# Parameter loads moved under an earlier stage, loads placed between stores, a causal mask moved to GpSimd and three weights to VectorE, in a two-layer transformer on one Trainium2 core

## The chip, the cores and the metric

The kernel runs as one program on one core of a Trainium2 chip. The metric is the device time of one execution in microseconds (us); lower is better. Five engines run beside each other in that core: TensorE (PE, with weight loads as PEld), VectorE (DVE), ScalarE (ACT), GpSimd (POOL) and SyncE (SP), which here only issues DMA transfers. Each engine executes its own list of instructions in order, and the lists are tied together by semaphores that are written out by hand.

## The reference

The input x has 4 sequences of 512 tokens with 128 features; a context has 4 sequences of 32 tokens. Six blocks follow each other, each on a layer norm of x, each added to x:

```python
x = x + hyena(ln(x))                   # gated long convolution
x = x + cross_attention(ln(x), ctx)    # 16 heads of 8, two sets of 32 keys, then two layer norms
x = x + decoder_block(ln(x))           # rms norm, rope, grouped attention, then mixture of experts, top 2
x = x + hyperbolic_attention(ln(x))
x = x + memory_attention(ln(x), ctx)
x = x + mixture(ln(x))                 # top 1
```

Two of them matter here. The grouped attention has 16 query heads in 4 groups; each group shares one key and value head, and a query sees only keys that are not later than itself:

```python
scores = jnp.einsum('bghsd,bgtd->bghst', Q, K) / jnp.sqrt(jnp.float32(D_K))
mask = jnp.triu(jnp.full((S, S), -1000000000.0, dtype=scores.dtype), k=1)
attn = jax.nn.softmax(scores + mask, axis=-1)
out = jnp.einsum('bghst,bgtd->bghsd', attn, V)
```

The hyperbolic attention weighs keys by exp(-arccosh(1 + u)), with u a ratio of squared distances. The kernel has two forms of that weight; the one that matters here ("form 0") is 1 / (1 + 2 s), with s a sum that GpSimd finishes.

## The kernel before

The stages run one after the other; each is one or more blocks, a block ends when all five engines have ended their lists, and only then the next block begins. Within a block the engines overlap.

**Convolution** (`hyena`). A layer norm block (SP issues the stage's loads there, last at line 475), then one block of matrix work. SP has nothing to do in that second block.

**Cross attention** (in `grouped_attention`, line 1827, and `cross_attention`, line 740). The block of the second layer norm ("ln2") also has SP issue 31 parameter loads: 23 of the class `CrossParams` (line 737) and 8 of the grouped attention (lines 1859 to 1863). The next block starts with a transposition of the context on PE (line 785), then the projections. In that block POOL (`beside`) builds the rotary table (line 1904), adds a bias to x (line 1908) and clears q and k (lines 1910, 1911); DVE first converts the causal mask, the identity and Wq (`casts`, lines 1889 to 1892), then spreads the keys over the heads (`spread_keys`, line 874), and goes through 32 pairs of heads: scores on PE, a maximum on DVE (line 898), an exponential on ACT. Scores have a ring of three buffers.

**Preparation of the queries** (`prepare_queries`, line 923). Layer norms, rotation and projection. Six results ("items": queries of four sequences, keys of the first, keys of the others) are split into three bf16 parts and stored to DRAM by SP, because the attention needs them in another layout. SP stores items 0 and 1, waits until they have landed, issues the loads of all four groups of the first sequence (`q_load`, lines 1871 and 1874, six DMAs for a group), stores items 2 to 5, and waits until all have landed. ACT computes in between the residual that the attention is added to (`normalise_x` into xn, line 1095).

**Grouped attention** (block "ga2"). 16 steps, one for a sequence and group. In a step PE goes through 16 units, four heads for each of four key tiles c. A unit has two parts: `max_scores` for the step after next (lines 2029 to 2032), whose maxima DVE takes (line 2145), and `attend` for this step (lines 2053 to 2056), whose exponentials ACT takes (line 2124). Both have a ring of three buffers. In `attend` the causal mask is a matmul of its own:

```python
if c < CH - 1:
    pe.matmul(psB[:, m % 3, P * c + P:SEQ], keys, queries[:, P * c + P:SEQ], start=True, stop=True)
out = psB[:, m % 3, P * c:P * c + P]
pe.matmul(out, ident_bf[:, :], mask_bf[:, 1, :], start=True, stop=False)
pe.matmul(out, keys, queries[:, P * c:P * c + P], start=False, stop=True).then_inc(b_scores, 1)
```

The product with the values (`values`, line 2067) for key tile 0, 1 and 2 comes after units 7, 11 and 15, that for tile 3 right behind; each waits for the four exponentials of its tile (`b_exp`). POOL copies the values of a step beside a column of ones (lines 2005, 2010) and is idle otherwise. SP writes the maxima back as extra rows of q (`put_maxima`) and loads the next sequence.

**Hyperbolic attention** (block "hb"). 128 units in 16 steps. DVE forms ratios (lines 2790, 2798, 2807), ACT takes roots (lines 2593 to 2600), POOL adds (line 2777), ACT takes logarithms (`logs`, lines 2609, 2611) and exponentials (`weights`, line 2616), each over a quad of four units (128x4096), and PE applies the weights to the values (line 2542) in four parts, of which parts c = 0 and 2 of the last steps use form 0. The loops of all engines are written over a common counter n; DVE has its last ratio at n = 128, then `last_sums` (line 2813, the sums of the last quad of form 1), then for each step `copy_out` (line 2819) and `output` (lines 2824, 2827), which PE's next step waits for.

## Time and profile before

| | us |
|---|---|
| median of 3 runs | 1341.55 (1337.5 to 1345.44) |
| the profiled execution, its own time | 1343.36 |
| its span, first to last instruction | 1341.5 |

| stage | from, to | length | PE busy | DVE busy | ACT busy | POOL busy | granted PE clock |
|---|---|---|---|---|---|---|---|
| convolution | 0 to 104.6 | 104.6 | 78.47 | 68.07 | 26.80 | 0.19 | 0.93 |
| ln2 and the loads of parameters | 104.6 to 120 | 15.4 | 4.79 | 9.44 | 4.87 | 0.00 | 0.51 |
| cross attention | 120 to 179 | 59.0 | 49.43 | 36.47 | 30.38 | 17.44 | 0.93 |
| preparation | 179 to 250.2 | 71.2 | 30.62 | 47.72 | 42.57 | 0.00 | 0.65 |

All times are in us from the first instruction. Busy time of an engine is the time in which at least one of its instructions runs; the clock is a share of TensorE's full speed. The rows quoted further below come from four views: the busy time of each engine in a window; the timeline, which lists instructions in order of time with start, length and, in brackets, how long the engine sat idle before and what released it ("x16" are 16 merged instructions); the groups by line and shape with busy time and mean length; and the same groups restricted to one engine.

### The profile page before, as it was taken

What the parts mean: (1) busy time and instruction counts of PE and PEld (TensorE: products, weight loads), DVE (VectorE), ACT (ScalarE), POOL (GpSimd) and SP (SyncE); (2) the same over time, 40 slices, a digit from 0 to 9 for tenths busy, and PEclk for the clock granted to TensorE, in tenths of its full rate; (3) what the DMA queues carried; (4) which work ended last, traced back from release to release, by engine and by line L of the source; (5) the groups of instructions that cost most, each with busy time, mean ns of one, the idle gap of its engine ahead of it and who ended that gap; (6) DMA issues with size and microseconds to landing.
All of it is one profiled execution on the core that took longest, in us unless ns stands there. A gap on an engine that the chain in (4) does not pass through costs nothing. (4 is left out here: it accounts for less than half of the span.)

```text
span 1341.5 us, 17636 instructions
## 1 busy us (share of the span) xinstructions
PE 966.3 (72%) x5609; PEld 498.9 (37%) x5609; DVE 916.7 (68%) x2002; ACT 778.7 (58%) x1011; POOL 535.9 (40%) x426
## 2 busy tenths in 40 slices
PE   5885955599998529995566776788888774445475
PEld 2452342366665429995210011111111111144365
DVE  5676677578884454444889899989999996165301
ACT  4302667156666313442434999999999999621121
POOL 0003100000000025652256888878887887000363
PEclk9986986589999659998665566655556665755587
DMA  4002000222110126673143000010000100021244
GB/s 148 0 0 47 0 1 27 78 61 72 37 36 2 40 80 213 202 209 127 41 148 94 29 24 23 25 42 29 23 24 28 43 1 0 0 66 37 79 124 132
DMA packets 60939, 80.26 MB, mean 60 GB/s; under 512 B 15089, under 2 KB 38061, under 8 KB 60593
## 3 DMA queue, kind: packets, MB, share of 16 engines
q1 hardware_dynamic: 51856, 67.34, 16.8%
q0 software_dynamic: 3968, 8.13, 2.0%
q10 hardware_dynamic: 5024, 3.67, 0.9%
q8 instruction: 47, 0.77, 0.2%
q14 instruction: 44, 0.35, 0.1%
HBM read 63.57 MB, written 15.34 MB: 59 GB/s over the span
## 5 line engine op out<-in xcount | busy, mean ns | idle before, releaser
L2777 POOL TENSOR_TENSOR hb_t<-hb_t,hb_r 128x512 f32<-128x512 f32 x248 | 363.5, 1503 | 68.1 <-ACT hb_r L2593 66.6
L2790 DVE TENSOR_SCALAR hb_dpos<-hb_psR 128x1024 f32<-128x1024 f32 x128 | 155.8, 1217 | 17.1 <-PE hb_psR L2520 12.2
L2542 PE MATMUL hb_psO<-hb_t,ha_va 128*9 128x512 f32 x512 | 111.1, 967 | 70.7 <-ACT hb_t L2616 70.7
L2798 DVE SCALAR_TENSOR_TENSOR hb_t<-hb_psR,hb_dpos 128x1024 f32<-128x1024 f32 x128 | 155.1, 1212 | 0.4 <-PE hb_psR L2529 0.4
L2529 PE MATMUL hb_psR<-ha_q,ha_k 20*128 20x512 bf16 x256 | 119.6, 564 | 47.4 <-DVE hb_dpos L2790 47.3
L2124 ACT ACTIVATE ga_att<-ga_psB 128x512 f32<-128x512 f32 (+3 forms) x256 | 102.1, 453 | 72.5 <-PE ga_psB L2056 67.8
L2145 DVE TENSOR_REDUCE ga_nm<-ga_psA 128x1 f32<-128x128 f32 (+3 forms) x256 | 114.4, 485 | 37.4 <-PE ga_psA L2032 33.9
L2520 PE MATMUL hb_psR<-ha_q,ha_k 78*128 78x512 bf16 x256 | 120.3, 569 | 9.4 <-DVE hb_t L2798 4.1
L2616 ACT ACTIVATE hb_t<-hb_t 128x4096 f32<-128x4096 f32 x32 | 113.8, 3602 | 0.0
L2807 DVE SCALAR_TENSOR_TENSOR hb_r<-hb_t 128x1024 f32<-128x1024 f32 x64 | 102.7, 1604 | 0.0
L1711 DVE SCALAR_TENSOR_TENSOR m2x_e_hT<-m2x_e_psG,m2x_e_bias,m2x_e_act_out 128x128 f32<-128x128 f32 x156 | 43.9, 344 | 62.8 <-remote 42.1
L1596 POOL DMA_INDIRECT m2x_e_xt<-m2x_tokens,m2x_source x39 | 37.8, 970 | 101.7 <-POOLq L1379 74.2
L1596 POOL DMA_INDIRECT m1x_e_xt<-m1x_tokens,m1x_source x23 | 22.2, 967 | 134.4 <-POOLq L1379 120.3
L2031 PE MATMUL ga_psA<-ga_mask_bf,ga_ident_bf 128*128 128x128 bf16 x256 | 59.8, 235 | 15.5 <-PEq L989 14.4
L2529 PEld LDWEIGHTS hb_psR<-ha_q,ha_k 20*128 20x128 bf16 x256 | 15.5, 102 | 147.2 <-DVE hb_dpos L2790 126.1
L1680 ACT ACTIVATE m2x_e_act_out<-m2x_e_psU,m2x_e_bias 128x128 f32<-128x128 f32 x156 | 44.7, 371 | 42.6 <-PE m2x_e_psU L1631 24.0
L2593 ACT ACTIVATE hb_r<-hb_r 128x4096 f32<-128x4096 f32 x16 | 57.9, 3617 | 15.9 <-DVE hb_r L2807 15.8
L2520 PEld LDWEIGHTS hb_psR<-ha_q,ha_k 78*128 78x128 bf16 x256 | 19.0, 112 | 126.6 <-DVE hb_t L2798 62.4
L2599 ACT ACTIVATE hb_r<-hb_t 128x4096 f32<-128x4096 f32 x16 | 57.6, 3602 | 4.1 <-DVE hb_t L2798 4.1
L2032 PE MATMUL ga_psA<-ga_k,ga_q 72*128 72x128 bf16 x256 | 59.7, 235 | 0.0
L2611 ACT ACTIVATE hb_t<-hb_t,ha_one 128x4096 f32<-128x4096 f32 x16 | 59.4, 3710 | 0.2
L2600 ACT ACTIVATE hb_t<-hb_t,ha_one 128x4096 f32<-128x4096 f32 x16 | 59.1, 3694 | 0.0
(477 smaller groups left out, 2141.9 us busy)
## 6 DMA issues: line engine op xcount, KB each, us to landing
m2x_e_w<-in_L_ffn_W_dram SPq DMA_DIRECT2D x78, 256.0 KB
m1x_e_w<-in_L_ffn_W_dram SPq DMA_DIRECT2D x23, 256.0 KB
ga_q<-qx SPq DMA_DIRECT2D x48, 96.0 KB
ha_q<-hqx SPq DMA_DIRECT2D x48, 96.0 KB
ha_k<-hkx SPq DMA_DIRECT2D x48, 96.0 KB
hy_fwd<-in_const_fwd_dram SPq DMA_DIRECT2D x1, 2048.0 KB
f_down<-in_L_ffn_W_dram ACTq DMA_DIRECT2D x4, 512.0 KB, 4.8
hsx<-hp_aparts SPq DMA_DIRECT2D x6, 288.0 KB, 4.0
```

Source lines behind the costliest of these rows:

```text
L1596: pool.indirect_dma_start(out=xt[:, t % XR, :], out_offset=None, in_=ex.tokens, in_offset=bass.IndirectOffsetOnAxis(ap=source[:, t:t + 1], ...
L2031: pe.matmul(out, ident_bf[:, :], mask_bf[:, 0, :], start=True, stop=False)
L2124: act.activation(att[:, g % 2, c, i, P * c:SEQ], psB[:, m % 3, P * c:SEQ], ACT.Exp, scale=SCALE).then_inc(b_exp, 1)
L2145: dve.tensor_reduce(nm[:, g % 2, i, c:c + 1], psA[:, (16 * it + n) % 3, 0:P * c + P], AX.X, ALU.max, negate=True).then_inc(a_max, 1)
L2520: mm = pe.matmul(psR[:, dist_slot(n), i, :], k[0:ROWS, it % 2, i0 + i, P * c:P * c + P], q[0:ROWS, it % 2, i0 + i, :], start=True, stop=True)
L2529: mm = pe.matmul(psR[:, side_slot(n), i, :], k[SIDE:SIDE + SROWS, it % 2, i0 + i, P * c:P * c + P], q[SIDE:SIDE + SROWS, it % 2, i0 + i, : ...
L2542: mm = pe.matmul(psO[32 * i:32 * i + VW, :], va[:, CH * (it // G) + c, HPG * (it % G) + i, :], t[:, (2 * it + form) % T_QUADS, 2 * half + ...
L2616: act.activation(tt, tt, ACT.Exp, scale=(-1.0, -2.0)[form]).then_inc(w_ready, 1)
L2777: half_sum = pool.tensor_tensor(tt, tt, rr, ALU.add)
L2790: dve.tensor_scalar(dpos[:, n % 2, :], psR[:, dist_slot(n), :, :].rearrange("p i t -> p (i t)"), 0.0, None, ALU.max).then_inc(dpos_ready, 1)
L2798: dve.scalar_tensor_tensor(out=unit(t, n), in0=psR[:, side_slot(n), :, :].rearrange("p i t -> p (i t)"), scalar=CAP, in1=dpos[:, n % 2, :] ...
L2807: dve.scalar_tensor_tensor(out=unit(r, n), in0=tt, scalar=1.0, in1=tt, op0=ALU.add, op1=ALU.mult).then_inc(m_ready, 1)
```

## The change

It has five parts.

1. The 31 parameter loads of both attentions are issued by SP in the second block of the convolution; their tiles live in an outer stage. The ln2 block has no SP list any more.
2. `casts` moves on DVE from the start of the cross attention to the end of its second sequence (b = 1, last pair).
3. In the preparation, SP issues the loads of groups 0, 1 and 2 one by one ahead of the stores of items 2, 3 and 4; the load of group 3 and the wait for the stores go to the start of SP's list in ga2. The residual into xn leaves ACT and becomes 16 instructions of POOL in ga2, one at the end of each step.
4. In `attend`, for c < 3, the mask matmul goes and the two others become one. Instead POOL sets the weights of later keys to zero after the exponentials (`affine_select` over 128x4x128), and `values` waits for that (`cut`).
5. In hb, one quarter of form 0's weights of step 14 and half of those of step 15 are taken from ACT and computed by DVE as 2 s + 1 and a reciprocal.

The diff, cut to its core:

```diff
@@ hyena
         with st.block() as block:
+            block.sync(ahead)
...
@@ cross_attention
                 ch.link(dve.memset(vn[:, :, :, :], 0.0))
-                casts(dve, ch)
                 dve.wait_ge(params, 16 * NPAR)
...
                         if b + 2 < BATCH:
                             spread_keys(b + 2)
+                        if b == 1:
+                            casts(dve, ch)
...
@@ prepare_queries
                 store(0)
                 store(1)
                 sp.wait_ge(stored, 32)
-                first_loads(sp)
                 for n in range(2, len(ITEMS)):
+                    if n < 5:
+                        q_load(sp, 0, n - 2)
                     store(n)
-                sp.wait_ge(stored, 16 * len(ITEMS))
...
-                normalise_x(0, 0, xn, residual_ready)
...
-                normalise_x(1, 0, xn, residual_ready)
...
-                normalise_x(2, 0, xn, residual_ready)
...
-                normalise_x(3, 0, xn, residual_ready)
...
@@ grouped_attention
-            layer_norm(nc, "ln2", x, xn, xnT, ident, sync=fetches)
+            layer_norm(nc, "ln2", x, xn, xnT, ident)
...
+                    q_load(sp, 0, GROUPS - 1)
                     put_maxima(0, 0)
+                    sp.wait_ge(stored, 16 * STORES)
...
+                    def cut_future(it, c):
+
+                        pool.wait_ge(b_exp, 16 * it + 4 * c + 4)
+                        weights = att[:, it % 2, c, :, P * c:P * c + P]
+                        pool.affine_select(out=weights, in_=weights, pattern=[[0, HPG], [1, P]], compare_op=ALU.is_ge, fill=0.0,
+                                           base=0, channel_multiplier=-1).then_inc(cut, 1)
+
+                    def residual(g):
+
+                        pool.tensor_scalar(xn[:, g, :], x[:, g, :], rstd[:, g:g + 1], shift[:, g:g + 1], ALU.mult, ALU.add).then_inc(residual_ready, 1)
+                        pool.wait_ge(residual_ready, g + 1)
+
+                    spread(0)
+                    for it in range(STEPS):
+                        for c in range(CH - 1):
+                            cut_future(it, c)
+                            if c == 1 and it + 1 < STEPS:
+                                spread(it + 1)
+                        residual(it)
...
+                        out = psB[:, m % 3, P * c:SEQ]
                         if c < CH - 1:
-                            pe.matmul(psB[:, m % 3, P * c + P:SEQ], keys, queries[:, P * c + P:SEQ], start=True, stop=True)
-                        out = psB[:, m % 3, P * c:P * c + P]
-                        pe.matmul(out, ident_bf[:, :], mask_bf[:, 1, :], start=True, stop=False)
-                        pe.matmul(out, keys, queries[:, P * c:P * c + P], start=False, stop=True).then_inc(b_scores, 1)
+                            pe.matmul(out, keys, queries[:, P * c:SEQ], start=True, stop=True).then_inc(b_scores, 1)
+                        else:
+                            pe.matmul(out, ident_bf[:, :], mask_bf[:, 1, :], start=True, stop=False)
+                            pe.matmul(out, keys, queries[:, P * c:SEQ], start=False, stop=True).then_inc(b_scores, 1)
...
-                        pe.wait_ge(b_exp, 16 * it + 4 * c + 4)
+                        if c < CH - 1:
+                            pe.wait_ge(cut, (CH - 1) * it + c + 1)
+                        else:
+                            pe.wait_ge(b_exp, 16 * it + 4 * c + 4)
...
@@ hyperbolic_attention
+            OWN = ((STEPS - 2, 3), (STEPS - 1, 2), (STEPS - 1, 3))
...
+                        if c == 2 and it >= STEPS - 2:
+                            pe.wait_ge(own_ready, (1, len(OWN))[it - STEPS + 2])
...
+                    def own_weight(m):
+                        it, k = OWN[m]
+                        tt = t[:, (2 * it) % T_QUADS, k, :]
+                        dve.wait_ge(sum_ready, 2 * (UNITS * it + k + 1))
+                        dve.tensor_scalar(tt, tt, 2.0, 1.0, ALU.mult, ALU.add).then_inc(own_sum, 1)
+                        dve.wait_ge(own_sum, m + 1)
+                        dve.reciprocal(tt, tt).then_inc(own_ready, 1)
...
                         if n == TOTAL + 2:
+                            own_weight(0)
                             last_sums()
+                        if n == TOTAL + 5:
+                            own_weight(1)
+                            own_weight(2)
...
@@ program
+            def ahead(sp):
+                cp.fetch(nc, sp)
+                gp.fetch(sp)
...
-                grouped_attention(nc, A, x, xn, xnT, ident, preload=ex.fetch_weights)
+                    grouped_attention(nc, cp, gp, x, xn, xnT, ident, preload=ex.fetch_weights)
```

`logs` and `weights` on ACT take the units that are left of a quad: three of four in step 14, two of four in step 15, for form 0 alone. `spread` is the former copy of the values on POOL.

## Rows read from the trace of the kernel before

**Rows 1.** Busy time by window: ga2, and the hyperbolic attention.
```profile
core 0: us, PE busy (x) PEld busy (x) DVE busy (x) ACT busy (x) POOL busy (x), PEclk, DMA share, GB/s
...
250.20:433.90 183.70, 174.18 (x2000) 116.74 (x2001) 140.01 (x368) 109.05 (x273) 3.75 (x18) 0.93 0.14 38
...
642.00:1174.00 532.00, 388.38 (x1220) 75.44 (x1220) 453.19 (x456) 466.22 (x195) 391.59 (x270) 0.59 0.12 36
```

**Rows 2.** Timeline, end of ln2 and start of the cross attention.
```profile
115.04 0.60 ACT L196 ACTIVATE s_xnT<-ln_tp 128x512 f32<-128x512 f32 x1 [0.64 <-PE ln_tp L206]
...
119.10 0.51 SPq L1863 DMA_DIRECT2D ga_mask<-in_const_causal_dram  x1
...
120.05 0.45 PE L785 MATMUL xa_ps<-all_ident,xa_ctx 128*128 128x128 f32 x1 [5.04 <-PEq L142]
```

**Rows 3.** Timeline, POOL and DVE in the cross attention.
```profile
124.92 5.93 POOL L1908 TENSOR_TENSOR all_x<-all_x,xa_beta 128x512 f32<-128x512 f32 x4
...
127.37 4.57 DVE L874 TENSOR_TENSOR xa_kbd<-xa_kT,xa_hmask 128x1024 f32<-128x1024 f32 x2 [3.01 <-ACT xa_kT L844]
...
130.91 6.92 POOL L1910 MEMSET ga_q<- 64x8192 bf16 x1
...
132.57 0.69 DVE L886 TENSOR_TENSOR xa_v<-xa_v,xa_pmask 128x512 f32<-128x512 f32 x1
...
143.20 1.22 DVE L874 TENSOR_TENSOR xa_kbd<-xa_kT,xa_hmask 128x1024 f32<-128x1024 f32 x1
```

**Rows 4.** Busy time by window, VectorE alone: the three casts.
```profile
122.00:124.50 2.50, 2.27 (x3) 0.50 0.00 0
```

**Rows 5.** Timeline, end of the preparation and start of ga2.
```profile
211.67 1.63 ACT L1095 ACTIVATE all_xn<-all_x,gp_shift,gp_rstd 128x128 f32<-128x128 f32 x4
...
240.31 2.04 SPq L1871 DMA_DIRECT2D ga_q<-qx  x3
...
243.71 1.62 SPq L1001 DMA_DIRECT2D qx<-gp_parts  x3
245.37 1.09 SPq L1001 DMA_DIRECT2D kx<-gp_parts  x1
...
250.25 0.26 PE L2031 MATMUL ga_psA<-ga_mask_bf,ga_ident_bf 128*128 128x128 bf16 x1 [14.40 <-PEq L989]
```

**Rows 6.** Busy time by window: one step of ga2, columns as in Rows 1.
```profile
293.30:303.70 10.40, 10.10 (x125) 6.91 (x125) 8.77 (x24) 6.74 (x18) 0.21 (x1) 1.00 0.31 88
```

**Rows 7.** Timeline, one step of ga2.
```profile
321.23 0.22 PE L2055 MATMUL ga_psB<-ga_mask_bf,ga_ident_bf 128*128 128x128 bf16 x1
321.29 0.22 PE L2056 MATMUL ga_psB<-ga_q,ga_k 75*128 75x128 bf16 x1
...
321.55 2.06 ACT L2124 ACTIVATE ga_att<-ga_psB 128x512 f32<-128x512 f32 x4 [1.02 <-PE ga_psB L2056]
...
324.54 0.28 PE L2053 MATMUL ga_psB<-ga_q,ga_k 75*128 75x256 bf16 x1 [0.30 <-ACT ga_att L2124]
...
324.87 1.07 PE L2067 MATMUL ga_psO<-ga_att,ga_va 128*32 128x512 f32 x8
```

**Rows 8.** Groups by line and shape, POOL: busy, mean ns of one.
```profile
L2736 POOL TENSOR_TENSOR hp_nrest<-hp_norm,hp_nparts 128x512 f32<-128x512 f32 x2 | 2.3, 1157 | 0.2
...
L2754 POOL TENSOR_SCALAR hp_gap<-hp_gap 128x512 f32<-128x512 f32 x1 | 1.5, 1504 | 0.1
...
L1997 POOL MEMSET ga_va<- 128x256 f32 x1 | 0.3, 317 | 110.6 <-POOLq L989 110.6
```

**Rows 9.** Timeline, end of the hyperbolic attention.
```profile
1138.61 0.68 DVE L2819 COPY hb_oT<-hb_psO 128x512 f32<-128x512 f32 x1
...
1155.62 7.11 ACT L2616 ACTIVATE hb_t<-hb_t 128x4096 f32<-128x4096 f32 x2
...
1162.77 4.51 PE L2542 MATMUL hb_psO<-hb_t,ha_va 128*9 128x512 f32 x24 [0.56 <-ACT hb_t L2616]
```

**Rows 10.** Timeline, VectorE in the memory attention: the nearest large reciprocal.
```profile
1194.05 0.43 DVE L3036 TENSOR_SCALAR mem_sim<-mem_e 128x512 f32<-128x512 f32 x1 [8.49 <-ACT mem_e L3025]
1194.51 3.35 DVE L3037 RECIPROCAL mem_sim<-mem_sim 128x512 f32<-128x512 f32 x1
```

**Rows 11.** Groups by line, ACT: the nearest activation over a quarter of a quad.
```profile
L2675 ACT ACTIVATE hp_aparts<-hp_arest 128x1024 bf16<-128x1024 f32 x2 | 2.1, 1056 | 3.7 <-POOL hp_arest L2764 2.9 <-DVE hp_arest L2891 0.8
```

More of the change, by code:

```diff
@@ L931, in prepare_queries @@
     KROWS = 4 * DH
-    w, o = cp.w, cp.o
-    gains = {1: cp.g1, 0: cp.g0}
+    w = cp.w
     with Stage(nc, "gp") as st:
@@ L946, in prepare_queries @@
         eps = st.sb("eps", [P, 2])
-        parts = st.sb("parts", [P, len(ITEMS), 3, SEQ], BF16)
         rest = st.sb("rest", [P, 3, SEQ])
@@ L1911, in beside @@
                 pool.memset(k[64:P, :, :], 1.0).then_inc(ones_ready, 1)
-            cross_attention(nc, cp, xnT, ident, beside, casts)
-            def first_loads(sp):
-                for g in range(GROUPS):
-                    q_load(sp, 0, g)
-            prepare_queries(nc, cp, x, xn, xnT, ident, rope, wqp, wk, wv, v, qx, kx, first_loads)
+            cross_attention(nc, cp, o, xnT, ident, beside, casts)
+            prepare_queries(nc, cp, o, x, xnT, ident, rope, wqp, wk, wv, v, qx, kx, parts, stored, rstd, shift, q_load)
         with Stage(nc, "ga2") as s2:
@@ L1942, in grouped_attention @@
             b_exp = s2.sem("b_exp")
+            cut = s2.sem("cut")
+            residual_ready = s2.sem("residual_ready")
             o_mm = s2.sem("o_mm")
```

137 lines of the change are left out of this document (74 added, 63 removed).

## The prediction

> **What bounds the kernel now.** I looked first at the busy times by window, then at the timeline around each edit. In ga2 PE is busy 174.18 of 183.70 us, POOL 3.75 [rows 1]: PE sets the length and POOL has room. The mean granted clock is 0.93 there and 1.00 in a step [rows 1, 6]; 0.07 x 183.70 / 0.5 = 26 us must have run at the half level, 1.2 GHz. In the hyperbolic attention no engine is busy for more than 466 of 532 us [rows 1]; only its end matters here, so that is read from the timeline. Two block changes are not set by work: in ln2 the last data of use is ready at 115.64, yet PE starts at 120.05, 0.44 us after the last parameter load is issued at 119.61 [rows 2]; and ga2 starts at 250.25 though SP issued its last store by 246.46 [rows 5], so the rest is the wait for the stores to land.
>
> **The change part by part.** All terms are against the profiled execution's own 1343.36 us, which is 1.8 above the median of 1341.55.
>
> Part 1. The list of 31 loads leaves ln2. The block then ends with ACT at 115.64; with the same 0.44 PE starts at 116.1. Gain 4.0. The loads cost 31 x 0.5 us of issue on SP [rows 2] in the convolution's second block, where SP has no list and the block is far longer than 15.5 us; should that cover fail, the stage would grow by what sticks out, at most those 15.5.
>
> A second effect: POOL now starts 4 us earlier with no parameter to wait for, so its addition to x (5.93 us, 124.92 to 130.85) no longer lies over the two spreads of DVE, which took 2.29 each beside it and 1.22 alone [rows 3]. POOL loses more waiting than the keys gain (it had waited for the last load), so I let one spread be freed: 4.57 − 3.2 = 1.35. Bounds 0 and 2 x (2.29 − 1.22) = 2.1. The rows also show an operation with two inputs from SBUF (line 886) that took 0.69 inside POOL's memset of 130.91 to 137.83 [rows 3]. I read from it that a memset does not slow DVE. The Trainium skill ("GPSIMD Engine Reference", Specifications) says that GpSimd shares its SBUF interfaces with VectorE and contends with its two-input instructions. By that rule the memset that follows would slow the second spread as the addition did, the gain would be about 0 and the sum 1.35 smaller; a memset reads nothing, and the row decides.
>
> Part 2. The casts (2.27 us [rows 4]) lay under DVE's wait for the keys, which it still idles in (3.01 us before 127.37 [rows 3]); taking them from there gains nothing. In the loop they stand between two pairs' maxima, with spread, maxima and later exponentials queued behind them; three score buffers absorb part. They also run without POOL beside them. I charge 0.8; bounds 0.2 (buffers absorb most) and 2.3.
>
> Part 3. SP's order was loads of four groups, then four stores, then the landing. The fourth group's load leaves (243.71 − 240.31 = 3.40) and so does the landing: the last store is issued by 246.46, 246.46 + 0.44 = 246.9 against 250.25, 3.35 [rows 5]. The xn activations leave ACT, 1.63 for four at 211.67 [rows 5] ahead of a deviation that later work waits for; I count 0.4. Sum 7.15; bounds 6 (the stores of items 4 and 5 wait for their data rather than SP) and 7.8. The moved load is six DMAs, 3.4 us ahead of the first rows of maxima on SP's queue; these need the first step's maxima, some 9 us into the stage, and group 3 is first read a whole step later, so the queue hides it. If not, up to 3.4 returns. The wait for the stores stands behind that, before loads of sequence 1, free. The 16 xn operations on POOL (some 0.5 each: a third of the 1504 ns of line 2754 [rows 8]) lie at the ends of steps, where POOL has nothing else.
>
> Part 4. Per step 12 mask matmuls go, each a slot of 321.29 − 321.23 = 0.06: 0.72. Not all of it shortens the step: PE already waits for ACT in the first half of a step (0.30 before 324.54 [rows 7]), so of the eight slots there I count two, 0.12; the four of key tile 2 count in full, 0.23. Gain 0.35. Against it stands the new wait. The exponentials of tile 0 end at 323.61, their product with the values starts at 324.87 [rows 7]: 1.26 us free, less 0.2 for the shorter unit between and one more semaphore, 1.06. affine_select was never run in the kernel before. Its nearest rows are 1157 ns (a two-input operation over 128x512) and 1504 ns (one input, busy time shared with others); from below, a memset of half the size takes 317, twice that is 0.63 [rows 8]. I take 1.16, the nearest in size and free of neighbours. It is late by 0.1 each step for tile 0: behind that wait stand PE's next units and, through them, ACT. Net 0.25 x 14 steps = 3.5. In the first steps at the half level PE alone decides and a slot is 0.11: 12 x 0.11 = 1.3. Together **4.8**; with 0.63 it is 6.2, with 1.5 about 0.
>
> Part 5. A unit of 1024 is about 7.11 / 8 = 0.89 of an exponential [rows 9], 1.06 with an own instruction [rows 11]; without a fixed part I take 0.85. ACT loses (1 + 2) units of two functions, 6 x 0.85 = 5.1: its last weights are done at 1157.6 instead of 1162.73 [rows 9]. DVE gains a reciprocal of 1024, 2 x 3.35, and 0.6 for 2 s + 1 [rows 10]: 7.3 each. The first stands in front of the last sums, which wait for ACT anyway. The other two come after the copy that ends at 1139.29 [rows 9]: 14.7 gives 1154.0. Behind them on DVE wait the output of step 13 and the copy of step 14, two pieces like that of 0.68, until 1155.4; PE waits for these, then has step 15's first part and the turning of a result, about 2.9, and the last three parts, 4.51 [rows 9]: 1162.8 instead of 1167.28. Gain **4.4**, so VectorE becomes the tail's bound. Bounds 2.5 (reciprocals beside POOL's last operations run a quarter slower) and 5.1.
>
> Sum: 4.0 + 1.35 − 0.8 + 7.15 + 4.8 + 4.4 = 20.9. 1343.4 − 20.9 = 1322.5; on the median's level 1320.7, so **1321**. All low ends together (4.0 + 0 − 2.3 + 6 + 0 + 2.5 = 10.2) give 1331, all high ones (4.0 + 2.1 − 0.2 + 7.8 + 6.2 + 5.1 = 25) 1317.
>
> **The rivals.** (a) The fourth part doesn't do what it says: the wait for `cut` takes the place of the mask's slots, with affine_select at 1.5 or delayed behind the copy of the values. ga2 gives 0, the sum is 16.1, the time 1325.5. For it: my price is above the free 1.06 already. 0.20.
>
> (b) All 12 slots count, since a shorter unit lets ACT start earlier too: 0.72 x 14 + 1.3 = 11.4, sum 27.5, time 1314. For it: PE busy 10.10 of 10.40, DVE only 8.77 [rows 6], so a step of 9.7 is possible. Against: the wait for ACT before 324.54. 0.12.
>
> (c) Slower: POOL becomes ga2's bound in the first half of a step. If affine_select costs two passes of line 2754's kind, 3.0 us, each step loses 3.0 − 1.06 − 0.35 = 1.6, 16 steps 25.5, against 16.1 from the other parts: 1351. ga2 itself loses from 1.06 + 0.35 = 1.41 on; from (T − 1.41) x 16 = 16.1, T = 2.4, the whole change does, and from 2.8 by more than 0.5%. Against it: nothing on POOL at this size takes over 1.5 [rows 8]. 0.05. The Trainium skill ("GPSIMD Engine Reference", its comparison of loops per element) says that data-dependent branching costs some 12 cycles an element at 1.2 GHz; if the selection were such a branch, an estimate from that page is 512 x 12 / 1.2 GHz = 5.1 us, and three in a step, 15.3, would exceed its 10.40 by 4.9, 78 us in ga2, a time near 1400. No row of before shows the operation; its condition is on indices, not on data.
>
> (d) The stretch at the half level doubles: 26 us of it do 13 us of PE's work, so a second one gives back up to 13 of the 20.9: about 1334. Against it: PE's work ahead of ga2 is the same and its pause there gets shorter. 0.07.
>
> **How the numbers follow.** My forecast has 0.56. About 0.5%, 6.7 us, is what a measurement of this kernel can tell from no change. The forecast, (a) and (b) are all faster by more: 0.88. (d) ends at that bound and goes to no change: 0.07. (c) is slower: 0.05. The range holds the forecast with its ends, (a) and most of (b), and stops short of (c): 1312 to 1333.
>
> **What would show it.** PE's transposition of the context at 116 instead of 120, the first spreads at 3.2 in place of 4.57; ga2's first matmul some 11 to 12 us earlier than 250.25, nothing idle before it for a load; AFFINE_SELECT rows near 1.16, a step of 10.15 in place of 10.40, and PE's products with the values idle behind POOL by some 0.1. If that idle time is over 0.35 a step, (a) holds, and the step stays at 10.4; over 1, (c). In the tail a reciprocal of 128x1024 near 6.7, PE's last products released by DVE's copy rather than ACT, the stage 4.4 shorter. The prediction is wrong if POOL or DVE ends up as the releaser of most idle time of PE in ga2, or if the sum of the first three parts is not near 11.7.

## The result and the profile after

The changed kernel takes 1312.01 us, median of 8 runs (1310.65 to 1313.52); the kernel before takes 1340.83 on the same chip (8 runs, 1337.5 to 1345.44). The ratio is 0.9781, with a 95% interval of 0.9762 to 0.9801. That is 28.8 us, where 20.9 were forecast. The sign was as said, but the sum was 8 us short, and 28.8 is more than all the high ends of its terms together (25). The range reaches down to 1312 only because it took in most of rival (b), and (b) did not occur: that the time touches the range is luck. The profiled execution spans 1310.4 us against 1341.5.

Which stages gave the time is read by laying the two traces beside each other and measuring each stage between the same two instructions.

| stretch | before | after | gain | forecast |
|---|---|---|---|---|
| ln2's last activation to the first product of the cross attention | 4.41 | 0.31 | 4.1 | 4.0 |
| cross attention, to the first instruction of the preparation | 58.96 | 55.47 | 3.5 | 0.55 (1.35 − 0.8) |
| preparation, to the first turning of rotated queries | 37.39 | 36.61 | 0.8 | 0.4 |
| from there to SP's first load | 13.09 | 11.79 | 1.3 | 0 |
| first load to ga2's first product | 20.76 | 13.16 | 7.6 | 6.75 |
| ga2 | 182.74 | 176.72 | 6.0 | 4.8 |
| hyperbolic attention, VectorE's 101st ratio to the end | 145.94 | 139.01 | 6.9 | 4.4 |

Between ga2 and that ratio the after trace is 0.6 slower (247.57 + 345.44 before, 247.34 + 346.29 after); the other stages are untouched and differ by under 2 us.

The cross attention of the kernel after, in the timeline of PE, POOL and VectorE (three answers of the same view, start and length first):

```profile
116.22 0.45 PE L786 MATMUL xa_ps<-all_ident,c_ctx 128*128 128x128 f32 x1 [0.94 <-PEq L142]
116.46 4.98 PE L789 MATMUL xa_ps<-s_xnT,c_Wq 128*128 128x512 f32 x8
...
119.09 5.91 POOL L1918 TENSOR_TENSOR all_x<-all_x,c_beta 128x512 f32<-128x512 f32 x4
...
122.46 3.62 DVE L875 TENSOR_TENSOR xa_kbd<-xa_kT,c_hmask 128x1024 f32<-128x1024 f32 x2 [5.62 <-ACT xa_kT L845]
...
124.69 2.84 PE L827 MATMUL xa_ps<-xa_qT,xa_kbd 128*128 128x512 f32 x6 [1.23 <-ACT xa_qT L849]
129.00 6.57 PE L827 MATMUL xa_ps<-xa_qT,xa_kbd 128*128 128x512 f32 x14 [1.47 <-ACT xa_att L860]
...
147.35 0.28 DVE L1899 CAST ga_mask_bf<-c_mask 128x256 bf16<-128x256 f32 x1
147.55 0.22 DVE L1900 CAST ga_ident_bf<-all_ident 128x128 bf16<-128x128 f32 x1
147.69 0.27 DVE L1902 COPY ga_wqp<-c_wq 128x128 f32<-128x128 f32 x1
```

The first line answers to 120.05 [rows 2]: the wait for the loads is gone, 0.3 after ln2's end. The two spreads took 3.62 where 4.57 stood [rows 3], with POOL's additions still beside the first and half of the second (until 125.00). What releases PE's first scores is now ACT's qT, not the spreads. The three casts cost 0.77 together, a third of what they took beside POOL [rows 4].

The end of the preparation, timeline of SP:

```profile
224.19 0.39 SPq L999 DMA_DIRECT2D qx<-ga_parts  x1
224.62 2.07 SPq L1885 DMA_DIRECT2D ga_q<-qx  x3
...
231.90 0.39 SPq L999 DMA_DIRECT2D qx<-ga_parts  x1
232.34 0.47 SPq L999 DMA_DIRECT2D kx<-ga_parts  x1
233.21 2.07 SPq L1885 DMA_DIRECT2D ga_q<-qx  x3
```

PE starts ga2 at 233.25, 0.44 after the last store's issue, as was worked out from rows 2 and 5. A store alone between loads takes 0.39 to 0.47 of SP where four in a row took 2.75 [rows 5].

In ga2, one step: the timeline, then the window of ten microseconds inside the steady steps, columns as in rows 1.

```profile
301.03 2.06 ACT L2152 ACTIVATE ga_att<-ga_psB 128x512 f32<-128x512 f32 x4 [0.95 <-PE ga_psB L2078]
...
303.23 0.63 POOL L2023 TENSOR_SCALAR_AFFINE_SELECT ga_att<-ga_att 128x512 f32<-128x512 f32 x1 [4.43 <-ACT ga_att L2152]
...
304.29 1.06 PE L2095 MATMUL ga_psO<-ga_att,ga_va 128*32 128x512 f32 x8
```

```profile
277.00:287.00 10.00, 9.64 (x104) 5.71 (x101) 8.91 (x24) 6.62 (x18) 2.50 (x5) 1.00 0.32 91
```

The selection takes 0.63. It begins 0.14 after the fourth exponential (303.09) and ends at 303.86, and the values start 0.43 later: nobody waits for POOL. The distance between equal instructions of neighbouring steps fell from 10.40 to 10.02.

The tail of the hyperbolic attention, timelines of VectorE, ACT and PE:

```profile
1097.90 6.55 DVE L2860 RECIPROCAL hb_t<-hb_t 128x1024 f32<-128x1024 f32 x1
...
1123.41 6.55 DVE L2860 RECIPROCAL hb_t<-hb_t 128x1024 f32<-128x1024 f32 x1
...
1130.32 0.68 DVE L2866 COPY hb_oT<-hb_psO 128x512 f32<-128x512 f32 x1
...
1128.58 5.40 ACT L2655 ACTIVATE hb_t<-hb_t 128x2048 f32<-128x2048 f32 x2
...
1131.14 1.89 PE L2575 MATMUL hb_psO<-hb_t,ha_va 128*9 128x512 f32 x8 [4.39 <-DVE hb_oT L2866]
1132.97 1.11 PE L2587 MATMUL hb_psT<-all_ident,hb_oT 128*128 128x128 f32 x4
1134.04 3.91 PE L2575 MATMUL hb_psO<-hb_t,ha_va 128*9 128x512 f32 x24
```

VectorE's copy ends at 1131.00 and starts a chain on PE that reaches the last three parts at 1134.04; ACT's last exponentials end at 1133.98. The two are level. Those parts took 3.91 where 4.51 stood [rows 9].

### The profile page after: what moved, and what is told of

Its sections match the earlier page's. It is cut to its first block and busy times, and to the rows that moved or that the text cites. A ratio compares the mean times of both kernels' runs of the same rounds, so it can differ in the third digit from the quotient of the medians.

```text
span 1310.4 us, 16936 instructions
## 1 busy us (share of the span) xinstructions
PE 958.6 (73%) x5225; PEld 474.4 (36%) x5225; DVE 943.9 (72%) x2008; ACT 762.9 (58%) x995; POOL 571.5 (44%) x490
## 3 DMA queue, kind: packets, MB, share of 16 engines
q1 hardware_dynamic: 51856, 67.34, 17.3%
## 5 line engine op out<-in xcount | busy, mean ns | idle before, releaser
L2560 PE MATMUL hb_psR<-ha_q,ha_k 20*128 20x512 bf16 x256 | 122.9, 577 | 46.4 <-DVE hb_dpos L2829 46.3
L2551 PE MATMUL hb_psR<-ha_q,ha_k 78*128 78x512 bf16 x256 | 125.1, 590 | 6.9 <-DVE hb_t L2837 2.0
L2655 ACT ACTIVATE hb_t<-hb_t 128x4096 f32<-128x4096 f32 (+2 forms) x32 | 111.2, 3522 | 0.0
L2846 DVE SCALAR_TENSOR_TENSOR hb_r<-hb_t 128x1024 f32<-128x1024 f32 x64 | 105.8, 1654 | 0.0
L2023 POOL TENSOR_SCALAR_AFFINE_SELECT ga_att<-ga_att 128x512 f32<-128x512 f32 x48 | 30.5, 634 | 134.1 <-ACT ga_att L2152 134.1
L2078 PE MATMUL ga_psB<-ga_q,ga_k 75*128 75x512 bf16 (+2 forms) x192 | 63.0, 342 | 7.0 <-ACT ga_att L2152 6.9
```

The lines of the kernel that those rows point to most:

```text
L2078: pe.matmul(out, keys, queries[:, P * c:SEQ], start=True, stop=True).then_inc(b_scores, 1)
L2551: mm = pe.matmul(psR[:, dist_slot(n), i, :], k[0:ROWS, it % 2, i0 + i, P * c:P * c + P], q[0:ROWS, it % 2, i0 + i, :], start=True, stop=True)
L2560: mm = pe.matmul(psR[:, side_slot(n), i, :], k[SIDE:SIDE + SROWS, it % 2, i0 + i, P * c:P * c + P], q[SIDE:SIDE + SROWS, it % 2, i0 + i, : ...
L2655: act.activation(tt, tt, ACT.Exp, scale=(-1.0, -2.0)[form]).then_inc(w_ready, 1)
L2846: dve.scalar_tensor_tensor(out=unit(r, n), in0=tt, scalar=1.0, in1=tt, op0=ALU.add, op1=ALU.mult).then_inc(m_ready, 1)
```

## The experiments

My theory after the result was: the terms that concern waits were sized right, the selection too dearly, and most of the missing time is TensorE's clock, which stands at its lower level for less time when the waits ahead of a stage go. The rival: the clock is a matter of each execution, and the surplus lies in the parts themselves, in GpSimd beside VectorE or in ScalarE. Stage lengths below are measured between the same instructions as above.

| kernel | median | ratio to before | cross attention | to turning | to first load | to ga2 | ga2 | end of hb |
|---|---|---|---|---|---|---|---|---|
| e1 loads in ln2 | 1316.85 | 0.9833 [0.981, 0.9856] | 58.98 | 36.58 | 11.16 | 13.18 | 176.36 | 138.93 |
| e2 xn on ACT | 1309.98 | 0.9781 [0.9758, 0.9804] | 55.70 | 37.02 | 11.28 | 13.17 | 176.44 | 138.94 |
| e3 mask on PE | 1317.41 | 0.983 [0.9804, 0.9855] | 57.04 | 36.59 | 11.03 | 13.14 | 182.70 | 139.38 |
| e4 no own weights | 1314.60 | 0.981 [0.978, 0.984] | 55.70 | 36.59 | 11.49 | 13.15 | 176.54 | 144.78 |
| e5 before again | 1338.93 | one run | 58.02 | 37.39 | 11.22 | 20.85 | 185.57 | 144.92 |
| e6 ln2 warm | 1310.65 | 0.9777 [0.976, 0.9795] | 55.75 | 36.59 | 11.06 | 13.15 | 176.29 | 139.24 |
| e7 warm in preparation | 1313.16 | 0.9799 [0.9782, 0.9816] | 55.59 | 40.99 | 8.53 | 15.63 | 175.90 | 139.09 |
| e8 select twice | 1318.39 | 0.9843 [0.9826, 0.9859] | 57.03 | 36.57 | 11.05 | 13.16 | 183.49 | 139.07 |
| e9 loads first | 1321.85 | 0.9841 [0.9824, 0.9859] | 55.69 | 36.59 | 11.47 | 20.87 | 179.13 | 139.20 |
| e10 warm, sized | 1313.20 | 0.9763 [0.9743, 0.9784] | 56.14 | 36.59 | 11.27 | 13.18 | 176.56 | 139.10 |
| e11 memset first | 1312.72 | 0.9765 [0.9747, 0.9784] | 55.40 | 36.59 | 11.81 | 13.20 | 176.81 | 139.99 |
| e12 own four | 1313.74 | 0.9776 [0.9748, 0.9805] | 55.48 | 36.58 | 11.69 | 13.17 | 176.63 | 140.55 |

**e1: the parameter loads back in ln2.**

```diff
-            block.sync(ahead)
-            layer_norm(nc, "ln2", x, xn, xnT, ident)
+            layer_norm(nc, "ln2", x, xn, xnT, ident, sync=fetches)
```

> The changed kernel with one thing undone: SP issues the 31 parameter loads in the ln2 block again. Theory A (the clock): the cross attention gained 7.3 us in the trace, of which only 4.1 were the loads and about 2.3 came because TensorE got its full clock sooner (query projection 4.98 instead of 6.09, no second stretch at the half level). With the loads back all of that goes: the first transposition of the context starts 4 us later against the end of ln2, the query projection takes about 6.1, and the time is near 1319. Theory B (the prediction's terms): the clock had nothing to do with the loads, only 4.0 plus up to 1.35 for the spreads returns, the projection stays near 5.0, and the time is near 1316.5.

The wait was 4.51 again and the cross attention 58.98, as before's 58.96, though the casts stayed in the loop. They cost 0.1 there: from the 21st product of scores to the last 16 products with the values it was 30.35, and 30.26 before. Windows of this kernel, columns as in rows 1 (the clock is the number behind POOL's):

```profile
120.40:126.60 6.20, 6.20 (x11) 2.68 (x12) 0.48 (x1) 0.28 (x1) 4.23 (x6) 0.58 0.21 53
126.60:135.00 8.40, 4.39 (x43) 2.17 (x41) 7.26 (x7) 4.99 (x10) 8.34 (x4) 1.00 0.01 2
135.00:143.20 8.20, 8.14 (x14) 3.12 (x14) 4.12 (x8) 5.23 (x15) 4.78 (x2) 0.79 0.00 0
```

The projection of the queries, 6.09 long, lies in the first window at a clock of 0.58, and 14 scores in the third at 0.79. In the kernel after, the same two windows had 0.70 and 1.00:

```profile
116.20:121.20 5.00, 4.98 (x9) 2.33 (x10) 0.48 (x1) 0.28 (x1) 4.89 (x6) 0.70 0.00 0
121.20:129.00 7.80, 4.61 (x43) 2.28 (x41) 6.47 (x7) 5.05 (x10) 7.74 (x4) 1.00 0.01 2
129.00:135.70 6.70, 6.57 (x14) 2.24 (x14) 4.17 (x9) 5.18 (x14) 4.72 (x2) 1.00 0.00 0
```

Between these two profiles part 1 is worth 4.2 + 3.5 = 7.7; the medians differ by 4.8, and the executions of one kernel spread over some 3 us. e2 and e5 below show how much of the 3.5 recurs.

**e2: the residual back on ScalarE.** The 16 activations stand at their old four places, and GpSimd's 16 operations go.

```diff
                 normalise_x(1)
+                keep_x(0)
                 deviation(2, 3)
...
-                        residual(it)
```

> The changed kernel with the 16 operations of the residual into xn back on ScalarE, at their four places in the preparation, and off GpSimd. Theory A: the four groups of 1.63 are only partly on the path, about 0.7 where the first stands ahead of a deviation and up to 0.8 more each where the others stand ahead of a split of the first key item, and the other 1.3 to 2 of the 2.1 us by which the first loads came earlier was the clock of the projections (1.08 instead of 1.92 for the same matmuls). Then the first load is 0.7 to 1.5 later against the start of the stage, the projections still reach the full clock, and the time is near 1313. Theory B: ScalarE was the bound of the stage's second half, all of the 2.1 us returns with the clock unchanged, and the time is near 1314.3. The prediction had 0.4, a time near 1312.4.

The turning came 0.4 later (37.02 against 36.6), exactly the term of the prediction, and nothing after it (11.28). The median is 1309.98 and the ratio the same as the changed kernel's: this piece of part 3 is worth at most 0.4. The 1.3 us between turning and first load in the result are therefore not ScalarE's.

Up to the end of the cross attention this kernel does what the changed kernel does, and yet the projection of the queries took 6.48, behind the same pause of 0.94 (timelines of PE, POOL and VectorE):

```profile
113.78 6.48 PE L789 MATMUL xa_ps<-s_xnT,c_Wq 128*128 128x512 f32 x8
116.39 4.91 POOL L1928 TENSOR_TENSOR all_x<-all_x,c_beta 128x512 f32<-128x512 f32 x4
121.28 2.36 DVE L875 TENSOR_TENSOR xa_kbd<-xa_kT,c_hmask 128x1024 f32<-128x1024 f32 x2 [7.12 <-ACT xa_kT L845]
126.56 6.57 PE L827 MATMUL xa_ps<-xa_qT,xa_kbd 128*128 128x512 f32 x14 [0.21 <-ACT xa_att L860]
```

The spreads began as POOL's last addition ended and took 2.36, so that the second group of scores (the last line) came only 0.24 later after the transposition of the context than in the changed kernel, 13.02 against 12.78, and the block took 55.70. In e4, e7 and e9 it was the same (projection 6.29 to 6.49, block 55.59 to 55.70); in e3, e8 and e12 the projection took 4.87 to 5.00, as in the changed kernel.

**e3: the mask back on TensorE.**

```diff
-                            pe.matmul(out, keys, queries[:, P * c:SEQ], start=True, stop=True).then_inc(b_scores, 1)
...
+                            pe.matmul(psB[:, m % 3, P * c + P:SEQ], keys, queries[:, P * c + P:SEQ], start=True, stop=True)
+                        out = psB[:, m % 3, P * c:P * c + P]
+                        pe.matmul(out, ident_bf[:, :], mask_bf[:, 1, :], start=True, stop=False)
+                        pe.matmul(out, keys, queries[:, P * c:P * c + P], start=False, stop=True).then_inc(b_scores, 1)
```

> The changed kernel with part 4 undone: the causal mask is a matmul of TensorE again for every key tile, and no selection on GpSimd. Theory A: the selection took 0.63 us, under the 1.06 that were free, so that part 4 gave its 0.35 a step and double slots in the first steps; undone, ga2 is 6 us longer, a step 10.4 instead of 10.0, the time near 1318. Theory B: what ga2 gained came from its earlier start and its clock, not from the mask; then under 3 us return and the time stays below 1315.

ga2 was 182.70 and a step 10.40 again: all 6.0 us are the mask's, as theory A had it.

**e4: all weights of form 0 on ScalarE.**

```diff
-            OWN = ((STEPS - 2, 3), (STEPS - 1, 2), (STEPS - 1, 3))
+            OWN = ()
```

> The changed kernel with part 5 undone: all weights of form 0 on ScalarE, no reciprocal of 1024 on VectorE. Theory A: the tail gained what ScalarE lost, 5.1, and 0.6 because the last products with the values ran in 3.91 instead of 4.51; undone, the last exponentials end 5.1 later against the start of the stage and the time is near 1317.7. Theory B (the prediction): VectorE's chain set the tail, the gain is 4.4, the time near 1316.4.

The end of the stage was 144.78 against 139.01, 5.8 longer, ScalarE's 5.1 and 0.7 in the last products (4.57 for 3.91). The median rose by 2.6 only, with runs from 1311.3 to 1317.8; the trace is the better measure of a piece this small.

**e5: the kernel before once more**, unchanged, in one execution.

> The kernel before, unchanged, profiled once more, to see which of its stretches at the half level recur. Theory A (the idle of TensorE ahead of the stage sets the clock): the query projection takes 6.09 again, a second half-level stretch falls into the cross attention again, and that block is 59 us again; the late rise in the preparation (11.3 us after the first turning of the rotated queries) may differ. Theory B (the phase of the clock is a matter of the execution): the cross attention is 55.5 to 57 in this one, and 3 us of part 1's 7.6 were luck of one profile.

The projection took 6.04 at a clock of 0.59, so that stretch recurs; the later one at 0.79 did not, but the last 16 products with the values took 2.92 for 1.92 at a clock that had fallen to half, and the block was 58.02. From turning to first load it was 11.22, not 13.09. In the first profile the projections of the preparation ran at 0.50 (219.3 to 227.4), here at 0.85 (219 to 227). ga2 took 185.57 in place of 182.74; near its end it had two stretches at the half level, 3.4 us each (from 416.0 and 426.3). Neither theory holds as a whole: the slow projection recurs, but e2 has it without the long pause; the 1.9 us ahead of the first load were a matter of one execution, and the changed kernel did not gain them as a rule.

**e6: TensorE kept busy in ln2, the loads still there.** 18 products of the identity, which nothing reads, stand behind PE's work of that block.

```diff
+                for _n in range(warm):
+                    pe.matmul(spare[:, 0:P], ident[:, :], ident[:, :], start=True, stop=True)
```

> As e1 (the 31 loads in the ln2 block), with one addition: behind its own work TensorE runs 18 products of the identity with itself in that block, about 4 us, in the time in which it waits for the loads; nothing reads them. Theory A (clock): the first transposition of the context still comes 4.5 us after ln2's last activation, but the query projection falls from 6.09 to about 5 or less, the second half-level stretch goes, and the cross attention is 56 to 57 in place of 58.98; the time is 2 to 3 below e1's 1316.85. Theory B (GpSimd's addition beside the spreads, or the late loads themselves, made the difference): the cross attention stays at 59.

Timeline and window of this kernel:

```profile
118.74 0.28 PE L216 MATMUL ln_spare<-all_ident 128*128 128x128 f32 x1
120.02 0.31 PE L787 MATMUL xa_ps<-all_ident,c_ctx 128*128 128x128 f32 x1 [1.01 <-PEq L143]
120.16 3.60 PE L790 MATMUL xa_ps<-s_xnT,c_Wq 128*128 128x512 f32 x8
```

```profile
120.00:123.80 3.80, 3.78 (x11) 1.89 (x12) 0.48 (x1) 0.28 (x1) 1.77 (x3) 1.00 0.37 92
```

The wait for the loads is whole (4.51), POOL's addition lies over both spreads, and yet the block fell from 58.98 to 55.75: the projection ran at full clock in 3.60. Both blocks have one half-level stretch of 3.4 us elsewhere (e1 in the 14 scores, e6 at the end), so the 3.2 us are those of a projection at the full clock. That is not what the moved loads had brought: with them, and without such products, the projection took 4.87 to 6.49.

**e7: the same in the preparation**, 16 products behind each of four sets of statistics, 22 + 22 behind the last projection.

```diff
+                for b in range(BATCH):
+                    pe.wait_ge(stats_ready[2], CH * b + CH)
+                    for _n in range(16):
+                        pe.matmul(psV[:, 0:P], ident[:, :], ident[:, :], start=True, stop=True)
                 turn_rot(0)
```

> The changed kernel with products of the identity that nothing reads on TensorE at two places where it is idle in the preparation: 16 behind each of four sets of statistics ahead of the first turning of the rotated queries, and 22 + 22 behind the last projection, while SP finishes. Theory A: with less idle time the clock is at its full level at the turning (1.11 for four transpositions falls to 0.64) and at the start of ga2; the first load comes 2 to 3 us earlier, and ga2, whose first 22 us ran at the half level, is up to 8 us shorter; the time falls to between 1301 and 1309. Theory B: the clock does not follow what TensorE does in these places, or falls again later for as long; the time stays within 2 us of 1312.

The products were too many: they ran to 212.37 and held the turning up by 4.4, and those at the end held ga2 up by 2.5. The turning and projections then ran at full clock and the first load came 8.53 after the turning in place of 11.2, as theory A expected; but as the turning was late, it came 1.1 later after the start of the preparation than in the changed kernel (49.5 against 48.4). ga2 hardly followed: the clock was at its full level for 7.8 us from its start and at half from there to 21.5, where the changed kernel has half to 22.5, and the length was 175.90 against 176.72. In the first ten microseconds, at 0.89 against 0.50, VectorE sets the pace, busy 9.02 of 10.00 with the maxima (window of this kernel):

```profile
236.50:246.50 10.00, 6.78 (x61) 4.27 (x62) 9.02 (x26) 1.28 (x1) 0.63 (x3) 0.89 0.13 39
```

**e8: each selection twice**, the same result.

```diff
+                        for again in range(2):
...
+                                pool.wait_ge(cut_first, (CH - 1) * it + c + 1)
```

> The changed kernel with each selection of GpSimd run twice, the second behind the first: about 1.35 us from the exponentials to the release in place of 0.63, the same result. The prediction put the free time at 1.06: then tile 0 is late by 0.3 in each of 16 steps and ga2 is 4 to 5 us longer, 181, the time near 1316.5. Rival: the three score buffers take up such a delay, ga2 stays at 176.5 to 177.5 and the time near 1312, so that the price of the selection had hardly mattered.

From the exponentials to the end of the second selection it was 1.48 (0.77 with one), the values started 0.15 later, and a step took 10.44 in place of 10.02: 16 x 0.42 = 6.7, and ga2 grew by 6.8. The groups by line of this kernel, PE and POOL:

```profile
L2101 PE MATMUL ga_psO<-ga_att,ga_va 128*32 128x128 f32 (+3 forms) x512 | 46.0, 454 | 6.1 <-POOL ga_att L2025 6.1
...
L2025 POOL TENSOR_SCALAR_AFFINE_SELECT ga_att<-ga_att 128x512 f32<-128x512 f32 x96 | 61.2, 637 | 110.3 <-ACT ga_att L2158 107.1
```

PE idles 6.1 behind POOL, where it idled nothing before. 1.48 − 0.42 = 1.06: the free time was what the prediction said, and no buffer stretches it.

**e9: SP's order of the preparation undone.**

```diff
+                for g in range(4):
+                    q_load(sp, 0, g)
...
-                    if n < 5:
-                        q_load(sp, 0, n - 2)
...
+                sp.wait_ge(stored, 16 * len(ITEMS))
```

> The changed kernel with SP's order of the preparation undone: all four groups' loads ahead of the stores of items 2 to 5, and the wait for the landing back in the block. Theory A: from the first load to the first product of ga2 it is 20.8 us again instead of 13.15 (one group's load 3.4, the stores 0.85 shorter when they stand one by one between loads, the landing 3.35), the time near 1319.5. The prediction's 6.75 would give 19.9 and 1318.7. Rival: the landing or the fourth group has to be waited for in ga2 in any case; then ga2 is shorter by what the preparation is longer and the time stays below 1316.

First load to ga2 took 20.87, 7.7 more, so the order and the wait are worth that. The four stores in a row take 2.73 here (last lines of SP's timeline):

```profile
233.85 1.61 SPq L999 DMA_DIRECT2D qx<-ga_parts  x3
235.50 1.08 SPq L999 DMA_DIRECT2D kx<-ga_parts  x1
```

ga2 was 179.13, 2.4 longer than with the new order, which no theory had asked for; the granted clock was at half until 28 us after its start, 22.5 in the changed kernel, and all of the 2.4 lies in the one step in which the clock rose (13.1 for 10.6). The median rose by 9.8.

**e10: warm products of a size that fits**, 28 at the start of ln2, 8 behind each set of statistics.

```diff
+                for _n in range(warm):
+                    pe.matmul(spare[:, 0:P], ident[:, :], ident[:, :], start=True, stop=True)
```

> The changed kernel with products of the identity that nothing reads, sized to end before TensorE's next work: 28 at the start of ln2, where it waits for the first normalised tile, and 8 behind each of four sets of statistics in the preparation. Theory A (clock): the transpositions of ln2 and the query projection run at the full level (projection near 4.1 for 4.98, cross attention near 54.5), the turning in the preparation too; the first load comes 8.5 us after the turning, as in e7, in place of 11.2, and the turning is not late as it was there. The time is near 1308. Theory B: TensorE was not the bound at these places, the gain is under 1 us.

The projection took 3.60 again, but 13 us after its start the clock fell while PE had work, and the block was 56.14, longer than without (window of this kernel):

```profile
129.60:136.40 6.80, 6.76 (x12) 2.78 (x12) 3.60 (x6) 4.26 (x12) 6.63 (x2) 0.75 0.00 0
```

The time is that of the changed kernel. Theory A was right for the projection and wrong for the block: in this execution a later half-level stretch took back what the products gained. It was wrong for the preparation too, where the first load came 11.27 after the turning and not 8.5.

**e11: GpSimd's memsets ahead of its additions.**

```diff
+                pool.wait_ge(rope_ready, 4)
                 pool.memset(q[64:P, :, :, :], 0.0).then_inc(ones_ready, 1)
                 pool.memset(k[64:P, :, :], 1.0).then_inc(ones_ready, 1)
+                pool.wait_ge(ones_ready, 2)
                 for b in range(BATCH):
```

> The changed kernel with GpSimd's order in the cross attention turned round: its two memsets ahead of its four additions to x, so that a memset and no addition lies beside VectorE's two spreads of the keys. Theory A (an operation of GpSimd that reads two inputs slows VectorE's two-input operations, a memset does not): the two spreads take 2.4 in place of 3.62, line 886 keeps 0.69 or rises to 1.04 if the additions reach it, the cross attention is 0.5 to 1.2 shorter, the time near 1311. Theory B, after the Trainium skill (GPSIMD Engine Reference, Specifications), where any access of GpSimd to SBUF shares the interface: the spreads stay at 3.4 to 3.6 beside the memset.

Timelines of VectorE and PE:

```profile
122.41 2.36 DVE L875 TENSOR_TENSOR xa_kbd<-xa_kT,c_hmask 128x1024 f32<-128x1024 f32 x2 [5.63 <-ACT xa_kT L845]
...
124.63 2.84 PE L827 MATMUL xa_ps<-xa_qT,xa_kbd 128*128 128x512 f32 x6 [1.23 <-ACT xa_qT L849]
127.69 6.56 PE L827 MATMUL xa_ps<-xa_qT,xa_kbd 128*128 128x512 f32 x14 [0.21 <-ACT xa_att L860]
...
165.95 2.68 PE L808 MATMUL xa_ps<-xa_att,xa_vn 128*32 128x512 f32 x16 [2.23 <-DVE xa_vn L908]
```

The spreads take 2.36, what they take alone: a memset beside them costs nothing. PE's first scores wait for ACT's qT and come no sooner; the maxima do, and PE is 1.3 ahead from its second group (127.69 for 129.00) to 165.95. Then the last values run in 2.68 for 1.92, at a half-level clock that the changed kernel reached later, and the block ends level, 55.40 for 55.47. In e3 and e8, whose block is that of the changed kernel, the clock fell at the same place and these products took 3.49 (57.04 and 57.03), so the fall is not shown to be a result of the lead.

**e12: two weights of step 14 on VectorE.**

```diff
-            OWN = ((STEPS - 2, 3), (STEPS - 1, 2), (STEPS - 1, 3))
+            OWN = ((STEPS - 2, 2), (STEPS - 2, 3), (STEPS - 1, 2), (STEPS - 1, 3))
```

> The changed kernel with one more weight of step 14 on VectorE (two of step 14 and two of step 15 in place of one and two). ScalarE loses another 2 x 0.85 = 1.7 us, VectorE's last sums and all behind them come 3.6 later. Theory A (the two engines are level in the changed kernel, both end at 1134.0): the tail is 3 to 3.7 longer, the last products are released by VectorE's copy, the time near 1315.5. Theory B (ScalarE sets the tail): it is 1.7 shorter.

The end of the stage was 1.5 longer (140.55), half of what theory A expected, and PE's last part was released by VectorE (timelines of VectorE and PE):

```profile
1112.05 4.56 DVE L2852 TENSOR_TENSOR hb_t<-hb_t,hb_r 128x1024 f32<-128x1024 f32 x4
...
1131.88 0.68 DVE L2866 COPY hb_oT<-hb_psO 128x512 f32<-128x512 f32 x1
1132.71 1.90 PE L2575 MATMUL hb_psO<-hb_t,ha_va 128*9 128x512 f32 x8 [8.71 <-DVE hb_oT L2866]
```

The last sums began 5.0 later in the stage and took 4.56 in place of 6.99, so that VectorE's copy came 2.5 later; the last products, which ran further into a full-clock stretch, were 1.0 shorter than in the changed kernel.

No variant beats the changed kernel: the ratios of e2, e6, e7, e10, e11 and e12 lie within its interval or overlap it.

## Why the forecast fell 8 us short, step by step

**Parts 1 and 2**: the wait was right, 4.1 for 4.0. The step that failed is the cross attention behind it, put at 1.35 − 0.8 = 0.55: the profiles gave 3.5 (58.96 to 55.47), 2.6 on means (58.65 over before, e1 and e5; 56.0 over the changed kernel, e2, e3, e4, e8, e9 and e12). Three things were in it.

The second effect itself was right in kind: VectorE's spreads, and the maxima that queue behind them, set when PE's second group of scores can start. The lines of before, the projection of the queries and that group:

```profile
120.29 6.09 PE L788 MATMUL xa_ps<-s_xnT,xa_Wq 128*128 128x512 f32 x8
...
134.85 8.18 PE L826 MATMUL xa_ps<-xa_qT,xa_kbd 128*128 128x512 f32 x14 [2.17 <-ACT xa_att L859]
```

The group started 14.8 after the transposition of the context here and 14.0 in e5, and 12.8 to 13.0 wherever the loads had moved (e11, which changes GpSimd's order, and e10, which adds products, left out): 1.0 to 2.0 for the 1.35. How long the projection took hardly mattered: 4.98 with spreads of 3.62 and 6.48 with spreads of 2.36 (e2) come to the same. In e11 both are short, and the group starts 1.25 sooner still.

The charge for the casts was wrong: without POOL beside them they take 0.77, and the loop pays 0.1 (e1), not 0.8.

The durations of PE's products were taken over from one trace of before, half-level stretches included, and a change of the clock was put at nothing. The 14 scores took 8.18 at 0.79 there and 6.57 at full clock in the changed kernel, some 1.5 us. This stretch came again in e1 and not in e5; a stretch at the end of the block came in e5, e6, e11, and also in e3 and e8, whose block is that of the changed kernel. Where it falls differs between executions, and what decides it stays open. Nor does the length of the pause settle the projection: behind 0.94 it took 4.87 to 6.49. Only e6 and e10, with products in the time ahead of it, had it at 3.60.

**Part 3** was right in its two main terms, 3.40 for the fourth group and 3.35 for the landing, and 0.4 for the activations (e2); another 0.4 ahead of the turning no run took apart. It missed that stores between loads issue faster, 2.75 to 1.8, so that the order is worth 7.6 to 7.7 (e9). The other 1.3 to 1.9 between turning and first load was the clock in one profile of before: behind the turning it was at half for 11.3 us there, 5.3 in e5 and 6.5 in the changed kernel. That is nothing that the change does.

**Part 4**: the mechanism was right; the step that failed is the price of the selection. The free time of 1.06 was confirmed by e8, but 0.63, the lower bound, was the duration, where 1.16 was taken as nearest in size. The lower bound was twice a memset, which reads nothing, while the selection has one input: that it met the duration is luck. With 0.63 the prediction itself gave 6.2, against 6.0 measured (e3). Rival (a), whose point was a duration at 1.5, did not come; e8 shows that from 1.06 on the wait does bite, at 0.42 a step for 1.48. Rival (b) fell: the step shortened by 0.38, not by 0.72. Rival (c) fell with the duration: 0.63, not 3.0. Its counter-argument, that nothing on POOL at this size takes over 1.5, did not hold in the trace of before, whose groups by shape have two longer operations with one input:

```profile
L2758 POOL TENSOR_SCALAR hp_apart<-hp_norm 128x512 bf16<-128x512 f32 x1 | 2.8, 2773 | 0.1
...
L2757 POOL TENSOR_SCALAR hp_apart<-hp_norm 128x512 bf16<-128x512 f32 x1 | 1.9, 1936 | 0.1
```

So the rows nearest in kind would have put it further off still. The sentence from the Trainium skill ("GPSIMD Engine Reference", its comparison of loops per element) on data-dependent branching does not bear on this operation: the estimate by it was 5.1 us, and 0.63 was measured. Rival (d) did not occur. Its arithmetic, half of each added microsecond, fits where PE sets the pace: e9 had 5.6 us more at the half level and a ga2 longer by 2.4. It does not fit the start of the stage, where VectorE does: e7 had the first 7.8 us at full clock, and ga2 was only 0.8 shorter.

**Part 5** gave 5.8 (e4) for 4.4; the 6.9 between the two profiles has 1.0 in it that e5 did not repeat (144.92 for 145.94). The step that failed is that VectorE would bound the tail. ScalarE's loss was 5.1, as worked out; VectorE's chain ended 0.8 earlier than forecast and is level with ScalarE (e12 tips it over), so that VectorE hardly kept the gain down; and the last products ran 0.6 shorter, as the clock rose 2.4 us after their start in place of 3.6.

Together 4.1 + 2.6 + 0.8 + 7.6 + 6.0 + 5.8 = 26.9, and up to 1.3 that one profile adds; 28.8 was measured between medians. The 1 to 2 us that are left are within what executions of one kernel differ by (ga2 of before took 182.74 and 185.57), and the runs did not settle them. The prediction is also wrong by a sign that it gave itself: its first three parts were to come to 11.7, and came to 4.1 + 2.6 + 0.8 + 7.6 = 15.1, 17.3 between the two profiles.

On the port the trace agrees with the Trainium skill ("GPSIMD Engine Reference", Specifications) for an addition with two inputs on GpSimd beside such an operation on VectorE: 2.29 against 1.22 [rows 3], and line 886 took 1.04 beside it in e5 and e6. For a memset beside it no slowing was measured (2.36 for two spreads in e11), and there the row that the prediction trusted decided rightly.

## What to carry to other kernels

When a wait ahead of a stage goes, do not move the stage over with its old durations. Its operations meet others than before, as the spreads met GpSimd's additions, so follow the chain that ends last through the new order. Look at the granted clock as well, and put what TensorE's products take at the other level into the bounds; profile the kernel before more than once, as a half-level stretch of one execution need not come again. Price an operation that the trace does not have by a range over all rows like it (here 0.63 to 2.77, and 0.63 came), and keep the free time behind it as a number of its own, since that decides. A gain of a few microseconds is better read between two instructions of the trace than between medians that spread over 3 us.

## What had not been expected of the hardware

A half-level stretch can also come while TensorE is at work: in e10 the clock was 1.00 from the projection on and 0.75 in 129.60 to 136.40, in e11 it fell earlier than in the changed kernel after the block had gained 1.3 us, and both times the gain was lost.

VectorE's additions of the last quad, 128x1024, took 6.99 for four when they ran at 1108, with GpSimd's additions of the same tile beside them until 1112.8, and 4.56 when they ran at 1112 (e12), where GpSimd's had ended at 1110.4. GpSimd pays for sharing as well: its four additions to x took 4.9 with no spread beside them (e2, e11), 5.9 beside a part of the two spreads, and 6.9 to 7.4 where both spreads lay inside them (e5, e6, e10). The times look as if the two engines took turns by whole instructions. In e5 GpSimd's third addition starts at 128.08, beside a spread that ends at 129.24, and ends 1.13 behind it, at 130.37; the second spread starts at 129.16 and ends 1.08 behind that addition, at 131.45. Alone a spread takes 1.22 and such an addition 1.25. No run tests this reading by itself.
